# Attention scores and maxima issued in bursts, with one ring of PSUM banks for scores and items

## The chip, the cores and the metric

The kernel runs on one core of one Trainium2 chip. The metric is the time of one execution on the device in microseconds (us); the median of three timed runs is given. A core has a matrix engine (TensorE, PE in the profile, with its weight loads as PEld), a vector engine (VectorE, DVE), an engine for functions (ScalarE, ACT), a general one (GpSimd, POOL) and one that issues transfers (SyncE, SP). Each works through its own list of instructions in order; semaphores tie the lists together. Matmul results land in PSUM, eight banks of 128 x 512 fp32 numbers.

## The reference, cut to what matters

The whole is a gated cross-attention block with a mixture of experts behind it. The change is in the attention alone. For each of 8 batches, a cross-attention over a context and then a self-attention, each with 16 heads of 16 numbers, 512 queries and 512 keys, width 256:

```
def _mha(x, ctx, mask, qw, qb, kw, kb, vw, vb):
    q = _split_heads(x @ qw + qb)
    k = _split_heads(ctx @ kw + kb)
    v = _split_heads(ctx @ vw + vb)
    scores = jnp.einsum('bqhd,bkhd->bhqk', q, k) / np.sqrt(D // H).astype(np.float32)
    if mask is not None:
        scores = scores + mask
    probs = jax.nn.softmax(scores, axis=-1)
    out = jnp.einsum('bhqk,bkhd->bqhd', probs, v)
    return out.reshape(x.shape[0], x.shape[1], D)
...
ca = _mha(input_tensor, ctx_tensor, ctx_attn_mask, cq_w, cq_b, ck_w, ck_b, cv_w, cv_b)
x = _self_output(ca, input_tensor, co_w, co_b, co_g, co_be)
sa = _mha(x, x, None, sq_w, sq_b, sk_w, sk_b, sv_w, sv_b)
x = _self_output(sa, x, so_w, so_b, so_g, so_be)
```

`_self_output` is a product with a weight, the residual and a layer norm. All products are kept to fp32 accuracy by splitting each factor into a high and a low part and adding three products.

## The kernel before, in words

**Units.** The attention is cut into 16 units, one for each batch and each of the two attentions, in the order c0 c1 c2 c3 s0 c4 s1 c5 s2 c6 s3 c7 s4 s5 s6 s7 (c cross, s self). `run` (L279) calls `start`, then `period` for each unit, then `end`, on every engine's list. While the scores of unit u are worked on, the projections of unit u+1 and the closing of unit u-1 are woven in.

**Scores and maxima.** A unit has 64 score matmuls, each 128 keys x 512 queries of one head (`score`, L1008 to L1016), and 64 matmuls for the maxima, each 128 queries x 512 keys of one head (`maximum`, L992 to L1006). Both use 50 or 52 rows of the array: an even head lies in rows 0 to 63, an odd head in rows 64 to 127. VectorE reduces each block of maxima from PSUM (`reduce_max`, L813 to L820); 16 of them are a group of four heads, which is turned (L829), split by GpSimd (item max0 to max3), and laid by two DMAs into the rows of the queries, so that the score matmul subtracts the maximum itself. ScalarE takes the exponential of each score block from PSUM (L754) into one of eight buffers. Four heads' values times probabilities are then summed in the bank OUT by `values` (L1018, matmul at L1027: eight records each). The maxima run 34 ahead of the scores (`LEAD`), so the second half of a unit works on the maxima of the next one; the first of these waits for its keys and queries (L995 to L999), which SP lays in place by DMA (`keep_parts`, `load_stack`, lines up to L416).

**Items.** An item is one bank's worth of other work: `in` (transposes of the input), `k`, `q`, `v` (projections), `at` (transposes of the summed output ev, L976), `tb` (transposes of the normalised output), `o` (output projection). `in`, `tb`, `at` are four transposes; `k`, `q` are six matmuls of 512 columns, `v`, `o` twelve of 256. A name with > belongs to unit u+1, >> to u+2, < to u-1. ScalarE takes `in`, `tb`, `k`, `q` out of PSUM into one of three staging buffers (L662, L664), from which GpSimd makes the high and low parts, and takes `v` out directly (L679); VectorE takes out `at` (reciprocal L782, product L784) and `o` (sum with the residual, L795).

**Order on TensorE.** A period has 32 slots. A slot is two scores, two maxima, and then either an item (even slots, `PERIOD_ITEMS`) or the values of the scores of two slots earlier (odd slots). Every wait is in the list of the engine that waits: a score waits for the exponential that used its bank last, a maximum for the reduce that used its bank last, an item for the eviction of the item ahead of it.

**Banks.** Three for scores, three for maxima, one for OUT, one for the items (`SCORE_BANKS, MAX_BANKS, MISC_BANKS = 3, 3, 1`).

**The other lists.** ScalarE does the two exponentials of a slot, with the last slot's item behind the first one, and the copy of OUT into ev at slots 2, 10, 18, 26. VectorE does the last slot's item, then the slot's two reduces, then steps of the moments of the sums and of the inputs at listed slots (`SUM_MOMENTS`, `X_MOMENTS`). GpSimd works through `POOL_ITEMS` in order; `finish` is the layer norm's close of the unit before. SP works through its own list of loads and stores (L439 on).

Of the kernel before, what the change touches and what calls it, by code (L numbers as in the profile page):

```python
# [11 lines left out]
AX = mybir.AxisListType  # L12
# [27 lines left out]
SCORE_BANKS, MAX_BANKS, MISC_BANKS = 3, 3, 1  # L40
SLOTS = NG * 2 * QT
# [52 lines left out]
def in_turn(slots, places):  # L94

    n, s = 0, 0
    turned = []
    for names in slots:
        turned.append([])
        for name in names:  # L100
            stage = None
            if kind_of(name) in STAGED:
                stage = s % STAGES
                s += 1
            turned[-1].append((name, n % places, stage))
            n += 1
    return turned


def period_banks(before, after, after2):  # L110

    return in_turn([[name for name in PERIOD_ITEMS.get(s, ()) if present(name, before, after, after2)]
                    for s in range(SLOTS)], MISC_BANKS)


def start_banks():
    return in_turn([START_ITEMS], 4)[0]


def end_banks():  # L120
    return in_turn([END_ITEMS], MISC_BANKS)[0]
# [53 lines left out]
def attention_phase(nc, ctx, A, scratch):  # L175
# [55 lines left out]
    SCORE, MAXIMA, OUT, MISC = 0, SCORE_BANKS, SCORE_BANKS + MAX_BANKS, SCORE_BANKS + MAX_BANKS + 1  # L231
    START_BANKS = (MISC, SCORE, SCORE + 1, SCORE + 2)
# [45 lines left out]

    def run(eng, start, period, end):  # L279
# [18 lines left out]
    def score_bank(e, par):  # L298
        return SCORE + (e + par * 64) % SCORE_BANKS

    def max_bank(m, par):
        return MAXIMA + (m + par * 64) % MAX_BANKS

    def last_in_bank(n, par, banks):

        if n >= banks:
            return n - banks
        return max(k for k in range(64 - banks, 64)
                   if (k + (1 - par) * 64 - n - par * 64) % banks == 0) - 64

    def max_place(m):

# [11 lines left out]
    def finish(pool, u, cross):  # L324
        root(pool, 1, t_var, t_root, u + 1)
        for qt in range(QT):
            pool.tensor_scalar(sum_tok[:, qt], sum_tok[:, qt], mv[:, 1, qt, 0:1],  # L327
                               rstd[:, 1, qt:qt + 1], ALU.subtract, ALU.mult) \
                .then_inc(t_normed, 1)
        pool.wait_ge(t_normed, u * QT + QT)  # L330
# [38 lines left out]
    with nc.Block() as block:  # L369
# [163 lines left out]
        def _(pool):  # L533
# [7 lines left out]
            def item(name, stage, u, cross, b):  # L541
                kind = kind_of(name)
                n = int(name[-1]) if name[-1].isdigit() else 0
# [39 lines left out]
                elif kind == "finish":  # L583
                    finish(pool, u, cross)
# [21 lines left out]
            def start(now, after):  # L606
                places = {name: stage for name, _, stage in start_banks()}
# [7 lines left out]
                for name in ("in0", "in1", "k0", "q0", "k1", "q1"):  # L615
                    item(name, places[name], 0, *now)
                low_of_weights(range(3, 8))
                pool.wait_ge(rows_folded, 2)
                for name in ("resid", "max0", ">in0", ">in1", ">ctx0", ">ctx1", ">resid", "max1"):
                    if name[0] == ">":  # L620
                        item(name.strip(">"), places.get(name), 1, *after)
# [1778 lines left out]
```

## Time and profile before

| what | us |
|---|---|
| timed, three runs | 1879.8 to 1888.86, median 1882.13 |
| the profiled execution, its span (it records no time outside of it) | 1894.1 |
| TensorE (PE) busy in the span | 1741.6 |
| VectorE (DVE) busy | 1447.1 |
| ScalarE (ACT) busy | 1213.3 |
| GpSimd (POOL) busy | 1166.6 |

The attention takes about the first half of the span; GELU and experts follow. Times in the rows below are microseconds from the start of the span. "L819" is a line of the kernel before. PE's matmuls are pipelined, so the duration of one overlaps the next; what a step costs is read from start to start. The text in brackets behind a row is the idle time of that engine before it, and what ended it; "issue" is a wait for which the profile shows no releaser.

### The profile page before, as it was taken

What the parts mean: (1) busy time and instruction counts of PE and PEld (TensorE: products, weight loads), DVE (VectorE), ACT (ScalarE), POOL (GpSimd) and SP (SyncE); (2) the same over time, 40 slices, a digit from 0 to 9 for tenths busy, and PEclk for the clock granted to TensorE, in tenths of its full rate; (3) what the DMA queues carried; (4) which work ended last, traced back from release to release, by engine and by line L of the source; (5) the groups of instructions that cost most, each with busy time, mean ns of one, the idle gap of its engine ahead of it and who ended that gap; (6) DMA issues with size and microseconds to landing.
All of it is one profiled execution on the core that took longest, in us unless ns stands there. A gap on an engine that the chain in (4) does not pass through costs nothing. (4 is left out here: it accounts for less than half of the span.)

```text
span 1894.1 us, 35132 instructions
## 1 busy us (share of the span) xinstructions
PE 1741.6 (92%) x11784; PEld 1271.4 (67%) x11784; DVE 1447.1 (76%) x2810; ACT 1213.3 (64%) x2256; POOL 1166.6 (62%) x1062
## 2 busy tenths in 40 slices
PE   3999999999999999999987998946999999999995
PEld 2455555555555555555535888846999999999995
DVE  4888787887877888888843889876777777877873
ACT  2377677776776777777775454524777776777773
POOL 5457456674565744555445565655778767777775
PEclk8799999999999999999989999977999999999998
DMA  6645655556654565654515567555767776777772
GB/s 173 141 114 108 134 131 128 125 100 133 139 118 116 106 136 130 130 117 106 113 65 194 191 246 265 190 197 198 226 212 225 234 227 201 249 214 223 237 223 40
DMA packets 132904, 310.38 MB, mean 164 GB/s; under 512 B 16858, under 2 KB 55386, under 8 KB 132468
## 3 DMA queue, kind: packets, MB, share of 16 engines
q1 hardware_dynamic: 117844, 287.31, 54.1%
q0 software_dynamic: 13440, 17.93, 4.8%
q10 hardware_dynamic: 1440, 2.89, 0.5%
q8 instruction: 94, 1.54, 0.4%
q14 instruction: 86, 0.70, 0.1%
HBM read 198.46 MB, written 109.35 MB: 163 GB/s over the span
## 5 line engine op out<-in xcount | busy, mean ns | idle before, releaser
L819 DVE TENSOR_REDUCE nz<-ps 128x1 f32<-128x512 f32 x1024 | 650.2, 683 | 175.0 <-PE ps L1005 173.0
L754 ACT ACTIVATE spare<-ps 128x512 f32<-128x512 f32 x1024 | 571.4, 601 | 265.7 <-PE ps L1015 261.2
L2025 POOL TENSOR_TENSOR kq<-slices_f,kq 128x256 fp32r<-128x256 f32 x224 | 297.6, 1448 | 104.3 <-ACT kq L2083 99.3
L1015 PEld LDWEIGHTS ps<-kq 52*128 52x128 f32 x1024 | 102.5, 185 | 284.2 <-ACT spare L754 192.0
L1005 PE MATMUL ps<-kq 50*128 50x512 f32 x1024 | 264.4, 445 | 19.2 <-DMA kq<-parts_kept 10.5
L1015 PE MATMUL ps<-kq 52*128 52x512 f32 x1024 | 270.9, 504 | 8.1 <-ACT spare L754 6.7
L1027 PE MATMUL ps<-spare,vaug 128*32 128x512 f32 x2048 | 277.1, 613 | 0.0
L1005 PEld LDWEIGHTS ps<-kq 50*128 50x128 f32 x1024 | 194.7, 309 | 38.9 <-issue 20.9
L1938 DVE TENSOR_TENSOR slices_f<-ps_f,slices_f 128x256 f32<-128x256 f32 x224 | 94.0, 420 | 120.9 <-ACT slices_f L2075 99.4
L2182 PE MATMUL ps_f<-kq 128*128 128x256 f32 x896 | 179.9, 284 | 5.9 <-DVE kq L1902 5.9
L2016 POOL DMA_INDIRECT out<-x_tok,targets x72 | 140.6, 1953 | 65.6 <-DMA out<-x_tok,targets 52.7
L2182 PEld LDWEIGHTS ps_f<-kq 128*128 128x128 f32 x896 | 145.3, 189 | 6.7 <-DVE kq L1902 6.7
L2075 ACT ACTIVATE slices_f<-ps_f 128x256 f32<-128x256 f32 x224 | 85.2, 380 | 82.8 <-PE ps_f L2182 82.0
L2182 PE MATMUL ps_f<-kq,we_hi 128*128 128x256 f32 x448 | 130.0, 290 | 7.7 <-DVE we_lo L1902 5.8
L1902 DVE TENSOR_TENSOR kq<-we_raw,kq 128x1792 fp32r<-128x1792 f32 x60 | 134.0, 2234 | 1.8 <-ACT kq L2062 1.6
L1902 DVE TENSOR_TENSOR we_lo<-we_raw,we_hi 128x1792 fp32r<-128x1792 f32 x57 | 133.2, 2337 | 0.4
L2182 PE MATMUL ps_f<-kq,we_lo 128*128 128x256 f32 x448 | 126.8, 283 | 0.0
L2182 PE MATMUL ps_f<-x_lo,kq 128*128 128x256 f32 x448 | 126.0, 281 | 0.0
L2182 PE MATMUL ps_f<-x_lo,we_hi 128*128 128x256 f32 x448 | 125.8, 281 | 0.0
L2083 ACT ACTIVATE kq<-slices_f 128x256 fp32r<-128x256 f32 x224 | 92.7, 414 | 44.5 <-DVE slices_f L1938 44.5
L2228 PE MATMUL ps_f<-kq 128*128 128x256 f32 x756 | 108.2, 282 | 2.9 <-POOL kq L2025 2.9
L1592 PE MATMUL ps_f<-kq 128*128 128x512 f32 x384 | 102.9, 404 | 8.2 <-DVE kq L1389 6.6
(258 smaller groups left out, 3945.9 us busy)
## 6 DMA issues: line engine op xcount, KB each, us to landing
we_raw<-in_experts_w SPq DMA_DIRECT2D x120, 896.0 KB, 5.0
kq<-parts_kept SPq DMA_DIRECT2D x384, 128.0 KB, 4.6
xs<-zeros SPq DMA_DIRECT2D x64, 518.0 KB, 7.3
parts_kept<-parts SPq DMA_DIRECT2D x64, 512.0 KB, 4.2
x_raw<-xs SPq DMA_DIRECT2D x32, 259.0 KB
maxima<-nsplit SPq DMA_DIRECT2D x64, 128.0 KB, 3.5
x<-sum_tok SPq DMA_DIRECT2D x16, 512.0 KB, 2.7
x_tok<-x SPq DMA_DIRECT2D x16, 512.0 KB, 4.0
```

The costliest lines, as they stand in the source:

```text
L754: act.activation(probs[:, e % 8], ps[:, score_bank(e, par)], ACT.Exp, scale=SCALE).then_inc(exp_made, 1)
L819: dve.tensor_reduce(nz[:, g % 2, place:place + 1], ps[:, max_bank(m, par)], AX.X, ALU.max, negate=True).then_inc(max_made, 1)
L1005: pe.matmul(ps[:, max_bank(m, par)], queries[:, qt], kst[block, par, pair, :], start=True, stop=True).then_inc(max_mm, 1)
L1015: pe.matmul(ps[:, score_bank(e, par)], kst[block, par, pair, kt * P:(kt + 1) * P], qst[block, par, pair, :], start=True, stop=True).then_i ...
L1027: ins = pe.matmul(ps[32 * j:32 * j + 32, OUT], vaug[:, par, kt, G * g + j], probs[:, (4 * kt + j) % 8], start=kt == 0, stop=kt == QT - 1, ...
L1592: ins = pe.matmul(out, l_, r_, start=n == 0, stop=n == len(terms) - 1)
L1902: dve.tensor_tensor(w_lo[n % 2][:, c], w_raw[:, c], w_hi[n % 2][:, c].bitcast(F32), ALU.subtract).then_inc(wlo_made, 1)
L1938: dve.tensor_tensor(u_f[:, pq % UPS], ps[:, slot_banks[q][0], GR:2 * GR], silu[:, pq % UPS], ALU.mult).then_inc(u_made, 1)
L2016: pool.indirect_dma_start(out=scratch["out"], in_=eo[:, n % 2, t], in_offset=None, out_offset=bass.IndirectOffsetOnAxis(ap=targets[:, n % ...
L2025: pool.tensor_tensor(u_lo[:, it], u_f[:, pq % UPS], u_hi[:, it].bitcast(F32), ALU.subtract).then_inc(ulo_made, 1)
L2182: ins = pe.matmul(ps[:, slot_banks[q][0], c * GR:(c + 1) * GR], left, right, start=m == 0, stop=m == len(terms) - 1)
L2228: ins = pe.matmul(ps[:, OUT_BANK + GT * k + t, 0:D], left, right, start=it == 0 and m == 0, stop=it == KI - 1 and m == len(terms) - 1)
```

## The change

The period is now eight blocks of eight scores and eight maxima. A block is three bursts with a gap behind each: burst 0 has scores 0, 1, 2, burst 1 has 3, 4, 5, burst 2 has 6, 7, each with as many maxima, in the order written out below. The gap behind burst 0 holds the values of the block before's second half, the gap behind burst 1 the two items of the block, the gap behind burst 2 the values of the block's first half. Where a burst has three, a score and a maximum stand side by side; to have them in different halves of the array, the two maxima at places 4 and 5 of eight change places (`max_place`).

The banks are three for a ring that scores and items take in turn, in TensorE's order (`places`), four for the maxima, one for OUT. A score or item waits until what stood three places ahead of it in the ring has been taken out of PSUM (`bank_of`, `frees`). The three staging buffers go round in the same way over the unit's border (`stage_of`); before, each period began with a wait for all. The items at the start have three banks instead of four.

VectorE and ScalarE do their items behind the three reduces or exponentials of burst 1. VectorE's moments are put at bursts. GpSimd's order is new, with `finish` cut into `scaled` and `shifted`. In the last unit the GELU weights' copies on ScalarE are put at other places.

The diff, cut to its core:

```diff
-SCORE_BANKS, MAX_BANKS, MISC_BANKS = 3, 3, 1
-SLOTS = NG * 2 * QT
+RING_BANKS, MAX_BANKS = 3, 4
+BLOCK_OF = ((0, 1, 2), (3, 4, 5), (6, 7))
+BLOCKS, BURSTS = H * QT // 8, 3 * H * QT // 8
...
-PERIOD_ITEMS = {0: [">k0"], 2: [">q0"], 4: ["<at3"], 6: ["<tb1"], 8: [">k1"], 10: ["<o0"],
-                12: ["<o1"], 14: [">q1"], 16: ["at0"], 18: [">v0"], 20: [">v1"], 22: ["at1"],
-                24: [">>in0"], 26: ["tb0"], 28: [">>in1"], 30: ["at2"]}
-X_MOMENTS = {7: 0, 8: 1, 9: 2, 10: 3, 11: 4}
-SUM_MOMENTS = {13: 0, 15: 1, 16: 2, 18: 3, 19: 4}
+BLOCK_ITEMS = ((">k0", ">q0"), ("<at3", ">k1"), ("<tb1", "at0"), ("<o0", "<o1"),
+               (">q1", ">v0"), ("at1", ">v1"), ("tb0", ">>in0"), ("at2", ">>in1"))
+X_MOMENTS = {5: (0,), 7: (1, 2), 8: (3,), 10: (4,)}
+SUM_MOMENTS = {12: (0,), 13: (1, 2), 14: (3,), 15: (4,)}
...
-POOL_ITEMS = [">k0", ">q0", "<tb1", "max2", ">k1", ">>norm", "max3", ">q1", "<finish", ">max0",
-              ">>ctx0", ">>ctx1", ">>in0", "tb0", ">>in1", ">>resid", ">max1"]
+POOL_ITEMS = [">k0", ">q0", "max2", ">k1", "<tb1", "max3", ">>norm", ">q1", "<scaled", ">max0",
+              ">>ctx0", ">>ctx1", "<shifted", "tb0", ">>in0", ">>in1", ">>resid", ">max1"]
...
-GELU_WEIGHT_SLOTS = (5, 6, 7, 8, 11, 13, 15, 17)
+GELU_WEIGHT_BURSTS = (5, 6, 7, 8, 9, 11, 12, 13)
...
+def places(units):
+
+    order = [(name.strip(">"), shifted(name, 0)) for name in START_ITEMS]
+    starting = len(order)
+    for u, now in enumerate(units):
...
+        for block, items in enumerate(BLOCK_ITEMS):
+            for burst, scores in enumerate(BLOCK_OF):
+                order += [(8 * block + e, u) for e in scores]
+                if burst == 1:
+                    order += [(name.strip("<>"), shifted(name, u)) for name in items
+                              if present(name, before, after, after2)]
+    order += [(name, len(units) - 1) for name in END_ITEMS]
+    bank, stage, held = {}, {}, []
+    for n, key in enumerate(order):
+        first = n < RING_BANKS or starting <= n < starting + RING_BANKS
+        bank[key] = (n % RING_BANKS, None if first else order[n - RING_BANKS])
+        if isinstance(key[0], str) and kind_of(key[0]) in STAGED:
+            stage[key] = (len(held) % STAGES, held[-STAGES] if len(held) >= STAGES else None)
+            held.append(key)
+    return bank, stage
...
-    def max_place(m):
-
+    def max_bank(u, n):
+        return MAXIMA + (u * 64 + n) % MAX_BANKS
+
+    def max_place(n):
+
+        m = n ^ 1 if n % 8 in (4, 5) else n
         return m // 16, m // 8 % 2, m // 2 % 4, m % 2
...
@@ in the period of ScalarE @@
+                for burst in range(BURSTS):
+                    block, part = burst // 3, burst % 3
+                    for e in (8 * block + k for k in BLOCK_OF[part]):
                         act.wait_ge(score_mm, u * 64 + e + 1)
...
+                        act.activation(probs[:, e % 8], ps[:, bank_of[e, u][0]], ACT.Exp,
                                        scale=SCALE).then_inc(exp_made, 1)
+                    if part == 0 and block % 2 == 0 and (block or before):
+                        outputs(u if block else u - 1, (block // 2 - 1) % NG)
+                    if part == 1:
+                        for name in BLOCK_ITEMS[block]:
+                            if present(name, before, after, after2):
+                                item(name.strip("<>"), *whose(name, u, now, before, after, after2))
...
@@ in the period of VectorE @@
+                for burst in range(BURSTS):
+                    block, part = burst // 3, burst % 3
+                    for m in (8 * block + k + LEAD for k in BLOCK_OF[part]):
                         if m < 64:
+                            reduce_max(u, m)
                         elif after:
+                            reduce_max(u + 1, m - 64)
+                    if before:
+                        for step in SUM_MOMENTS.get(burst, ()):
+                            sum_moments(dve, step, u - 1)
...
+                    if part == 1:
+                        for name in BLOCK_ITEMS[block]:
+                            if present(name, before, after, after2):
+                                item(name.strip("<>"), *whose(name, u, now, before, after, after2))
...
@@ score, and the period of TensorE @@
-                before = last_in_bank(e, par, SCORE_BANKS)
-                if positive(u * 64 + before + 1):
-                    pe.wait_ge(exp_made, u * 64 + before + 1)
+                bank, before = bank_of[e, u]
+                if before:
+                    pe.wait_ge(*frees(*before))
...
+                for block in range(BLOCKS):
+                    if block % 2 == 0:
+                        pe.wait_ge(nm_in, 64 * (u * NG + block // 2 + 1))
+                    (e0, m0), (e1, m1), (e2, m2) = of_burst(BLOCK_OF[0])
+                    score(u, e0, par)
+                    score(u, e1, par)
+                    highest(m0)
+                    highest(m1)
+                    score(u, e2, par)
+                    highest(m2)
+                    if block:
+                        values(u, (2 * block - 1) // QT, (2 * block - 1) % QT, par)
+                    elif before:
+                        values(u - 1, NG - 1, QT - 1, 1 - par)
+                    (e0, m0), (e1, m1), (e2, m2) = of_burst(BLOCK_OF[1])
+                    score(u, e0, par)
+                    highest(m0)
+                    score(u, e1, par)
+                    score(u, e2, par)
+                    highest(m1)
+                    highest(m2)
+                    for name in BLOCK_ITEMS[block]:
+                        if present(name, before, after, after2):
+                            item(name.strip("<>"), *whose(name, u, now, before, after, after2))
+                    (e0, m0), (e1, m1) = of_burst(BLOCK_OF[2])
+                    score(u, e0, par)
+                    score(u, e1, par)
+                    highest(m0)
+                    highest(m1)
+                    values(u, 2 * block // QT, 2 * block % QT, par)
```

## Rows read from the trace of the kernel before

**Rows 1.** The page's head: span and number of instructions.

```profile
span 1894.1 us, 35132 instructions
```

**Rows 2.** Stretches: us; busy PE, PEld, DVE, ACT, POOL; clock, DMA, GB/s.

```profile
126.04:886.57 760.53, 752.58 (x4684) 408.74 (x4680) 620.80 (x1195) 540.20 (x1014) 448.23 (x462) 0.99 0.58 123
536.52:598.37 61.85, 60.02 (x364) 31.97 (x360) 47.24 (x89) 41.65 (x78) 34.52 (x36) 0.94 0.55 114
656.07:714.87 58.80, 57.64 (x364) 31.42 (x360) 47.10 (x89) 41.54 (x78) 34.53 (x36) 1.00 0.56 119
772.10:829.34 57.24, 57.24 (x364) 31.30 (x360) 47.08 (x89) 41.54 (x78) 30.89 (x33) 1.00 0.58 121
569.24:576.07 6.83, 6.83 (x29) 3.10 (x28) 4.86 (x11) 3.85 (x7) 0.00 (x0) 0.50 0.89 134
```

**Rows 3.** Timeline of PE at 784: start, duration, line, operation, count, idle before.

```profile
783.83 0.55 PE L1005 MATMUL ps<-kq 50*128 50x512 f32 x2
784.31 0.66 PE L931 MATMUL ps<-ident,at_tok 128*128 128x128 f32 x4
784.90 0.50 PE L1015 MATMUL ps<-kq 52*128 52x512 f32 x2
785.24 0.40 PE L1005 MATMUL ps<-kq 50*128 50x512 f32 x2
785.57 1.06 PE L1027 MATMUL ps<-spare,vaug 128*32 128x512 f32 x8
...
787.23 0.50 PE L939 MATMUL ps<-a_hi,w_hi 128*128 128x512 f32 x1
...
788.49 0.40 PE L939 MATMUL ps<-a_hi,w_lo 128*128 128x512 f32 x1
788.82 0.51 PE L1015 MATMUL ps<-kq 52*128 52x512 f32 x2
```

**Rows 4.** Timeline of PE at 80, scores apart.

```profile
80.14 0.94 PE L1005 MATMUL ps<-kq 50*128 50x512 f32 x2
81.02 1.07 PE L1027 MATMUL ps<-spare,vaug 128*32 128x512 f32 x8
```

**Rows 5.** Timeline of all engines at 82, a score awaiting its bank.

```profile
82.01 0.50 PE L1015 MATMUL ps<-kq 52*128 52x512 f32 x2
...
82.35 0.40 PE L1005 MATMUL ps<-kq 50*128 50x512 f32 x2
...
82.55 1.09 ACT L754 ACTIVATE spare<-ps 128x512 f32<-128x512 f32 x2 [0.99 <-PE ps L1015]
82.59 0.40 PE L1015 MATMUL ps<-kq 52*128 52x512 f32 x1
82.78 0.69 DVE L819 TENSOR_REDUCE nz<-ps 128x1 f32<-128x512 f32 x1 [0.57 <-PE ps L1005]
...
83.20 0.50 PE L1015 MATMUL ps<-kq 52*128 52x512 f32 x1 [0.21 <-ACT spare L754]
```

**Rows 6.** Timeline of PE in unit 8, first maximum of unit 9.

```profile
567.33 0.62 PE L1005 MATMUL ps<-kq 50*128 50x512 f32 x2 [1.83 <-issue]
```

**Rows 7.** Timeline of POOL in unit 7, first and last of its run.

```profile
517.91 1.03 POOL L320 TENSOR_TENSOR rstd<-var_eps,neg_half 128x4 f32<-128x4 f32 x1 [6.31 <-DVE var_eps L348]
...
541.84 0.46 POOL L538 TENSOR_TENSOR nsplit<-nzt,nsplit 128x128 fp32r<-128x128 f32 x1
```

**Rows 8.** Groups of ACT in unit 12: busy us, mean ns, idle.

```profile
L662 ACT ACTIVATE staged<-ps 128x512 f32<-128x512 f32 x4 | 2.4, 594 | 0.0
```

**Rows 9.** Timeline of DVE at 402, reduces to the end of item at.

```profile
401.73 1.29 DVE L819 TENSOR_REDUCE nz<-ps 128x1 f32<-128x512 f32 x2 [0.38 <-PE ps L1005]
...
403.55 0.42 DVE L784 TENSOR_TENSOR at_tok<-ps,rden 128x256 f32<-128x256 f32 x1
```

**Rows 10.** Timeline of DVE at 517, the moments' gather.

```profile
517.20 0.14 DVE L344 COPY settled<-stats 128x1 f32<-128x1 f32 x1
...
517.74 1.28 DVE L819 TENSOR_REDUCE nz<-ps 128x1 f32<-128x512 f32 x2
```

More of the change, by code:

```diff
@@ L91, in present, with shifted @@
     return True
[L94 to L121, printed above, removed]
+def shifted(name, u):
+    return u + (2 if name.startswith(">>") else 1 if name.startswith(">") else
+                -1 if name.startswith("<") else 0)
+def places(units):
+    order = [(name.strip(">"), shifted(name, 0)) for name in START_ITEMS]
+    starting = len(order)
+    for u, now in enumerate(units):
+        before = units[u - 1] if u else None
+        after, after2 = (units[u + n] if u + n < len(units) else None for n in (1, 2))
+        for block, items in enumerate(BLOCK_ITEMS):
[13 more added lines that the diff above has]
+    return bank, stage
 def positive(count):
@@ L653, in _, with up @@
         def _(act):
-            held = {}
-            def up(ready, done, count, bank, stage, name, u, b, bias=None):
+            def up(ready, done, count, bank, name, u, bias=None):
+                stage, before = stage_of[name, u]
                 act.wait_ge(ready, count)
-                for s, freed in held[stage]:
-                    act.wait_ge(s, freed)
-                held[stage] = [staged_frees(name, u, b)]
+                if before:
+                    act.wait_ge(*staged_frees(*before))
                 if bias is None:
@@ L710, in start @@
                 act.wait_ge(cols_in, 16)
[L711 to L712 removed]
+                for name in START_ITEMS:
                     if name == "v0":
@@ L716, in start @@
                     if name[0] == ">":
-                        item(name[1:], START_BANKS[place], stage, 1, *after, 1)
+                        item(name[1:], 1, *after)
                     else:
-                        item(name, START_BANKS[place], stage, 0, *now, 0)
+                        item(name, 0, *now)
                 act.wait_ge(w_lo_dve, 2)
@@ L736, in end @@
                 outputs(u, NG - 1)
-                held.update({n: [] for n in range(STAGES)})
-                for name, place, stage in end_banks():
-                    item(name, MISC + place, stage, u, *now, u % 2)
+                for name in END_ITEMS:
+                    item(name, u, *now)
             def period(u, par, now, before, after, after2):
-                banks = period_banks(before, after, after2)
-                last = [(in_lo_made, (u + 2) * KD)] if after else []
-                held.update({n: list(last) for n in range(STAGES)})
-                late = []
-                for s in range(SLOTS):
-                    if s % 8 == 2 and (s > 8 or before):
-                        outputs(u if s > 8 else u - 1, (s // 8 - 1) % NG)
-                    for half in range(2):
-                        e = 2 * s + half
+                for burst in range(BURSTS):
+                    block, part = burst // 3, burst % 3
+                    for e in (8 * block + k for k in BLOCK_OF[part]):
                         act.wait_ge(score_mm, u * 64 + e + 1)
@@ L940, in product, with item @@
                 return ins
-            def item(name, bank, u, cross, b):
-                for s, count in taken[bank]:
-                    pe.wait_ge(s, count)
-                taken[bank] = [frees(name, u, b)]
+            def item(name, u, cross, b):
+                bank, before = bank_of[name, u]
+                if before:
+                    pe.wait_ge(*frees(*before))
                 kind, n = kind_of(name), int(name[-1])
@@ L1067, in end @@
                 values(u, NG - 1, QT - 1, u % 2)
-                for name, place, _ in end_banks():
-                    item(name, MISC + place, u, *now)
+                for name in END_ITEMS:
+                    item(name, u, *now)
             def period(u, par, now, before, after, after2):
-                last = [(at_norm, u * NG - 1)] if before else []
-                if u == 0:
-                    last.append((in_up, 2 * KD))
-                taken.update({MISC + n: list(last) for n in range(MISC_BANKS)})
@@ L1077, in period, with of_burst @@
[L1077 to L1096 removed]
+                def of_burst(scores):
+                    return [(8 * block + k, 8 * block + k + LEAD) for k in scores]
```

167 lines of the change are left out of this document (59 added, 108 removed).

## Prediction

> **What bounds the kernel now.** I read the page first. Its slices show TensorE busy in nine tenths and more nearly everywhere; the change touches the attention alone, so only that stage counts, and the span is 1894.1 us [rows 1]. Then I cut the attention by its sixteen units (one unit is 64 scores and 64 maxima) at the first score of each. The thirteen units 1 to 13 take 760.53 us. An undisturbed one takes 57.24 us with TensorE busy for all 57.24, VectorE for 47.08 and ScalarE for 41.54 [rows 2]. So TensorE's order sets the pace, and I took its timeline next, to see what a step costs from its start to the next one's start.
>
> A pair of scores takes 0.34, a pair of maxima 0.33 (785.24 to 785.57), a short item of four transposes 0.59, a long item 1.59 (787.23 to 788.82) [rows 3]. The values' eight matmuls take 0.99 (81.02 to 82.01) [rows 4, 5]. Before, a unit has 32 slots of 0.67, 16 values, 8 long and 8 short items: 21.4 + 15.8 + 12.7 + 4.7 = 54.6. The other 2.6 us are maxima that wait for VectorE to free one of three banks: at 783.83 such a pair takes 0.48 instead of 0.33 [rows 3].
>
> A second limit lies across units. In six of the thirteen (2, 4, 6, 8, 9, 10) the first maximum of the next unit waits for keys and queries that come by DMA; at 567.33 TensorE idled 1.83 us for it [rows 6], and after such a wait of unit 8 it ran at clock 0.50 (1.2 GHz) for 6.83 us [rows 2]. These units hold 760.53 - 13 x 57.24 = 16.4 us more. The chain to it begins at GpSimd, with the root behind the moments' gather, and runs without a gap to the split of the last maxima: 517.91 to 542.30, 24.4 us [rows 7]; then SP's loads and DMAs follow.
>
> **The change part by part.** I time one block (8 scores) from its first score S0, with S, M for score and maximum, I0 and I1 for its two items, V for values.
>
> *The bursts.* Burst 0 is S S, M M, S beside M, then V: 0.34 + 0.24 (82.35 to 82.59, maxima to a score behind them [rows 5]) + 0.33 = 0.91. A lone score with maxima behind it took 0.88 to the next V (80.14 to 81.02 [rows 4]); that row holds one maximum more, so I bound a score beside a maximum by 0.24 and 0.55, which puts the burst between 0.82 and 1.13, and take 0.91, a third pair like the others. Against three quarters of the old pairs this is even; the saving per block is one gap. The score and maximum of a burst lie in different row halves, as the pairs do now, so they should run together.
>
> *Four banks for maxima.* They take away the 2.6 us per unit; nothing else is then late there, since VectorE's reduces at 0.60 each stay within four banks.
>
> *Items behind each other.* The last matmul of a long item starts 0.33 before the next score (788.49 to 788.82) where inside the item steps are 0.23 [rows 3]. An item behind an item saves that 0.10 once a block; bounds 0 and 0.33.
>
> *The ring of three.* This is the part that costs. The order in the ring is S0 to S5, I0, I1, S6, S7: I0 needs S3's bank, I1 S4's, S6 S5's, S7 I0's and the next S0 I1's. None of this wait exists before, as items had their own bank.
> A score frees its bank 1.19 after its start: S at 82.01, exponential at 82.55, next score at 83.20, 0.65 after the exponential began [rows 5]. S3 starts at 0.91 + 0.99 = 1.90, so I0 at 3.09 (burst 1 alone would be over at 2.9). In blocks with the output's eviction, the even ones, it is 3.13. I1 follows after a long I0 at +1.49, after a short one at 3.58, when S4's exponential is out (exponentials come every 0.49: 1.09 for two [rows 5]).
> S7 waits until I0's result has left PSUM, and M6, M7 and V are queued behind S7 on TensorE.
> - Blocks 2 and 6 (tb, then a short item): ScalarE takes I0 after S3, S4 and S5: exponentials at 2.47, 2.97, 3.46, then the eviction, as long as an exponential (0.59 [rows 8]), from 3.95, free 0.65 later: 4.60. S6 was ready at 4.21.
> - Blocks 1, 5 and 7 (at): VectorE does six reduces first. M0's reduce starts 0.77 after S0 (82.01 to 82.78 [rows 5]); six are over at 0.77 + 0.61 + 4 x 0.60 + 0.68 = 4.46. These are the blocks with a finished group, so its transposition comes next, then reciprocal and product: 403.02 to 403.97, 0.95 [rows 9]. With 0.06 to the score behind it (0.65 less 0.59) the bank is free at 5.46. S6 was ready at 5.16 (block 7: 4.17). In block 5 the moments' gather lies between, 0.54 (517.20 to 517.74 [rows 10]): 6.00.
> - Blocks 0, 3, 4 (two long items): I0 leaves while I1 runs; nothing waits.
> A late S7 has lost its partner: 0.88 from it to V [rows 4] instead of 0.67.
>
> Block lengths (S7 + 0.88 + 0.99, or S6 + 0.67 + 0.99): 0: 7.87; 1: 7.33; 2: 6.47; 3: 7.81; 4: 7.86; 5: 7.87; 6: 6.47; 7: 7.33. Sum 59.0 against 57.24, so +1.8 per unit. Blocks 1, 5 and 7 hang on VectorE and don't care what the bursts cost; the other terms leave some 0.6 either way.
>
> The Trainium skill bears on this: "TensorEngine Tiling (Array Packing)", Tiling Modes, says that a change of tiling mode drains TensorE, and a block goes from eight such changes to six. The rows agree and give 0.09 (maxima to V 0.33, to a score 0.24) to 0.10 each; by the rule alone that would be 1.6 us a unit saved, where my sum lets it through only in blocks 0, 3 and 4, as in the others the bank is awaited anyway.
>
> *GpSimd's order, SP, ScalarE.* The closing of the sums is cut in two and its second half (4.8 us) goes behind the context's split, k1 ahead of tb1, max3 ahead of the norm. The run of 24.4 us keeps its length, and it ends as far into the next unit as before, since the root behind the gather in block 5 starts 18.5 us before the unit's end (536.52 - 517.91 = 18.6 now). The store on SP comes up to 4 us later, with only work behind it that waits for that run's end. Zero. The first maximum of the next unit, though, is reached 28.2 into the unit (7.87 + 7.33 + 6.47 + 6.15 + 0.34), now at the latest 567.33 - 1.83 - 536.52 = 29.0, so the DMA wait grows by 0.8 in six units: +5, bounds -16 and +10.
>
> *First and last units.* Units 0, 14 and 15 have fewer items, hence fewer waits: by the same count -2 and -1, and about -3 in unit 15, where the GELU weights are asked of ScalarE later. Together -6, bounds -12 and +5.
>
> **Sum.** 13 x 1.8 + 5 - 6 = +22. The sum is made on the profiled execution, 1894.1 us of span, 12.0 above the median of the three timed runs, 1882.1; I carry the difference over to the median: 1904.
>
> **The rivals.**
> 1. *Bank waits cost little, four banks and fewer gaps pay* (faster). For: 2.6 us of waits and the gaps go. Then S7 keeps its partner: blocks 7.87, 6.83, 5.87, 7.81, 7.86, 6.83, 5.87, 5.83, sum 54.8, -2.5 per unit: -32; the DMA wait then grows by 1.9 in six units, +11; ends -6: 1855. It is decided at VectorE: at must be out by 5.1 after S0 (4.1 in block 7). Against: six reduces alone last until 4.46.
> 2. *The longer unit gives the DMA chain its time back* (no change). The 16.4 us of waits and low clock vanish: 13 x 1.8 - 16 - 6 = +1: 1883. For: the chain of GpSimd, SP and DMA has a fixed length. Against: it begins at the gather, which moves along with the unit.
> 3. *Low clock after the new waits, or score and maximum not side by side* (slower still). Unit 8's 61.85 exceed 57.24 by 4.6, of which 1.8 is the idle time [rows 6] and 2.8 what the clock of 0.50 took after it [rows 2]. Should block 7's wait of 1.3 us bring this in every unit: 13 x 2.8 = +36: 1940. Against: unit 10 lost 1.6 to its wait and kept clock 1.00 [rows 2]. If the mixed pair ran in turn, 0.24 in eight blocks: +25, 1929.
> The Trainium skill says in "TensorE: Matmul & The Clock Gate", HAM oscillation, that waits between bursts put TensorE back to half clock; by it rival 3 gains, by unit 10's row it doesn't.
>
> **How the numbers follow.** My forecast has 0.60, its own range 1892 to 1916 (0.6 x 13 = 8 from the unit, the rest from DMA and ends). Rival 1 has 0.14, rival 2 0.13, rival 3 0.13. A measurement of this kernel can tell about 0.5%, 9.4 us: faster means under 1872.7, slower over 1891.5. Faster 0.13, slower 0.60 x 0.97 + 0.13 = 0.71, no change 0.16. 1876 to 1924 leaves out rival 1 and half of rival 3.
>
> **What would show it.** Right: a unit of about 59 us; S7 alone and late in blocks 1, 2, 5, 6, 7, started by VectorE's product or ScalarE's eviction; I0 some 0.2 behind burst 1; next to no maximum that waits for a bank; the idle before the first maximum of units 3, 5, 7, 9, 11 still there. Wrong: a unit under 57 us, S6 and S7 starting together in block 7, or no idle for the DMA.

## Result: 24 us slower, ratio 1.013

The changed kernel takes 1909.84 us (median of four runs, 1908.6 to 1912.13), the kernel before, run beside it, 1885.49. The ratio is 1.0131, with a 95% interval of 1.0107 to 1.0155. The page's head of after, with TensorE's row:

```profile
span 1906.7 us, 35135 instructions
PE 1721.4 (90%) x11784; PEld 1278.1 (67%) x11784; DVE 1431.8 (75%) x2810; ACT 1206.8 (63%) x2256; POOL 1166.8 (61%) x1062
```

Against [rows 1] the span grew by 12.6 us only. The first score of unit 15 starts 24.65 us later than in the trace of before. Unit 15 gives back 4.7: its last values start 20.0 later (1019.58 against 999.61). From there on the profiled execution of before took 894.4 us and that of after 887.1; how much of this is scatter between runs was not separated. So the two traces are compared by units. The stretches of after: units 1 to 13, unit 10, unit 11, and 7.2 us about the first maximum in unit 10 (columns as in [rows 2]):

```profile
125.20:913.42 788.22, 740.08 (x4684) 414.79 (x4680) 612.95 (x1195) 535.54 (x1014) 447.42 (x462) 0.98 0.55 119
674.28:737.98 63.70, 58.44 (x365) 32.01 (x362) 46.58 (x89) 41.22 (x78) 34.07 (x37) 0.95 0.51 110
737.98:795.74 57.76, 55.60 (x364) 31.67 (x360) 46.45 (x89) 41.14 (x78) 30.81 (x33) 1.00 0.57 122
704.20:711.40 7.20, 6.32 (x27) 1.98 (x29) 3.51 (x6) 1.83 (x4) 0.00 (x0) 0.54 0.65 144
```

Units 1 to 13 take 788.22 us against 760.53 [rows 2]: +27.7. But unit 11, in which nothing waits for DMA and the clock stays at 1.00, takes 57.76, only 0.52 more than the undisturbed 57.24 of before. 13 x 57.76 = 750.9, so 37.3 us of the 788.2 are disturbance, where before it was 16.4. The view of TensorE's waits in the same stretch says of what kind (line waited at, released by: us in total, times, longest). After:

```profile
PE ps L982 <- issue: 15.9, 7, 3.6
PE ps L992 <- DVE at_tok L762: 14.9, 26, 1.0
PE ps L917 <- ACT spare L738: 4.7, 26, 0.2
PE ps L909 <- ACT spare L738: 4.6, 26, 0.2
PE ps L982 <- DMA kq<-parts_kept: 3.5, 3, 1.5
```

and before, all there is:

```profile
PE ps L1005 <- issue: 7.8, 5, 2.4
```

L982 is the matmul of the maxima. Its two rows (one named "issue", one with the DMA named) are the first maximum of a unit, which waits for that unit's keys and queries: 19.4 us in ten units, against 7.8 in five. L992 is the score, waiting for VectorE's product; L909 and L917 are items that wait for an exponential. These three are the new waits for banks, 24.2 us together, and yet a unit is only 0.52 longer, as a gap per block and the waits of maxima (2.6 us a unit before) are gone. No row has a maximum that waits for VectorE.

Nearly all the rest of the 37.3 is the clock. In units 1 to 13 of after it was granted at 0.50 (1.2 GHz) for 30.7 us in seven stretches, which costs up to half of that, 15.4; in before for 17.1 us in three, 8.5. In after, five of the seven go with a wait for keys and queries (2.05 to 3.65 us of idle time, units 2, 4, 6, 8, 10). Two follow a wait of S7 in block 7, at the end of units 4 and 6; in the other eleven units the clock stayed at 1.00 there. PE at the end of unit 4, and the stretch behind the wait (columns as above):

```profile
368.74 0.50 PE L992 MATMUL ps<-kq 52*128 52x512 f32 x1 [0.80 <-DVE at_tok L762]
369.40 1.91 PE L1004 MATMUL ps<-spare,vaug 128*32 128x512 f32 x8
369.60:372.80 3.20, 3.20 (x14) 0.83 (x6) 1.53 (x3) 1.00 (x3) 3.20 (x3) 0.50 0.00 0
```

How a wait of the new ring looks, block 7 of unit 11, all engines (start, duration, engine, line, operation, idle before and who ended it):

```profile
792.40 0.68 DVE L797 TENSOR_REDUCE nz<-ps 128x1 f32<-128x512 f32 x1
...
792.78 0.50 PE L992 MATMUL ps<-kq 52*128 52x512 f32 x1
...
793.11 0.41 DVE L807 STREAM_TRANSPOSE nzt<-nz 128x128 f32<-128x128 f32 x1
793.37 0.20 DVE L760 RECIPROCAL rden<-ps 128x16 f32<-128x16 f32 x1
...
793.60 0.42 DVE L762 TENSOR_TENSOR at_tok<-ps,rden 128x256 f32<-128x256 f32 x1
...
794.07 0.50 PE L992 MATMUL ps<-kq 52*128 52x512 f32 x1 [0.79 <-DVE at_tok L762]
...
794.17 0.64 PE L982 MATMUL ps<-kq 50*128 50x512 f32 x2
...
794.75 0.64 PE L1004 MATMUL ps<-spare,vaug 128*32 128x512 f32 x4
```

S6 starts at 792.78. S7 needs the bank of item at2, and VectorE first ends its sixth reduce, turns, takes reciprocals and multiplies until 794.02. S7 starts at 794.07, and 0.68 later the values.

And the other wait, PE in unit 10:

```profile
705.08 0.81 PE L982 MATMUL ps<-kq 50*128 50x512 f32 x2 [3.05 <-issue]
```

TensorE idles 3.05 us and then runs at half clock, 1.2 GHz: the fourth stretch above has a mean granted clock of 0.54.

### The profile page after: what moved, and what is told of

Its sections match the earlier page's. It is cut to its first block and busy times, and to the rows that moved or that the text cites. A ratio compares the mean times of both kernels' runs of the same rounds, so it can differ in the third digit from the quotient of the medians.

```text
span 1906.7 us, 35135 instructions
## 1 busy us (share of the span) xinstructions
PE 1721.4 (90%) x11784; PEld 1278.1 (67%) x11784; DVE 1431.8 (75%) x2810; ACT 1206.8 (63%) x2256; POOL 1166.8 (61%) x1062
## 5 line engine op out<-in xcount | busy, mean ns | idle before, releaser
L797 DVE TENSOR_REDUCE nz<-ps 128x1 f32<-128x512 f32 x1024 | 637.3, 682 | 202.6 <-PE ps L982 201.4
L738 ACT ACTIVATE spare<-ps 128x512 f32<-128x512 f32 x1024 | 545.5, 601 | 212.0 <-PE ps L992 211.9
L992 PE MATMUL ps<-kq 52*128 52x512 f32 x1024 | 329.1, 471 | 19.1 <-DVE at_tok L762 16.0
L982 PE MATMUL ps<-kq 50*128 50x512 f32 x1024 | 313.5, 464 | 30.9 <-issue 15.9
L992 PEld LDWEIGHTS ps<-kq 52*128 52x128 f32 x1024 | 142.2, 190 | 289.2 <-ACT spare L738 124.2
L982 PEld LDWEIGHTS ps<-kq 50*128 50x128 f32 x1024 | 211.4, 308 | 43.3 <-issue 33.6
L2172 PE MATMUL ps_f<-kq 128*128 128x256 f32 x896 | 179.8, 284 | 5.9 <-DVE kq L1892 5.9
L2006 POOL DMA_INDIRECT out<-x_tok,targets x72 | 127.7, 1774 | 45.4 <-DMA out<-x_tok,targets 29.3
L530 POOL CAST parts<-staged 128x512 fp32r<-128x512 f32 x64 | 39.2, 613 | 181.6 <-ACT staged L656 145.5
L530 POOL CAST nsplit<-nzt 128x128 fp32r<-128x128 f32 x64 | 18.8, 294 | 150.1 <-DVE nzt L807 141.5
```

The source lines that it names most:

```text
L738: act.activation(probs[:, e % 8], ps[:, bank_of[e, u][0]], ACT.Exp, scale=SCALE).then_inc(exp_made, 1)
L797: dve.tensor_reduce(nz[:, g % 2, place:place + 1], ps[:, max_bank(u, m)], AX.X, ALU.max, negate=True).then_inc(max_made, 1)
L982: pe.matmul(ps[:, max_bank(u, m)], queries[:, qt], kst[block, u % 2, pair, :], start=True, stop=True).then_inc(max_mm, 1)
L992: pe.matmul(ps[:, bank], kst[block, par, pair, kt * P:(kt + 1) * P], qst[block, par, pair, :], start=True, stop=True).then_inc(score_mm, 1)
L2006: pool.indirect_dma_start(out=scratch["out"], in_=eo[:, n % 2, t], in_offset=None, out_offset=bass.IndirectOffsetOnAxis(ap=targets[:, n % ...
L2172: ins = pe.matmul(ps[:, slot_banks[q][0], c * GR:(c + 1) * GR], left, right, start=m == 0, stop=m == len(terms) - 1)
```

## Experiments

Theory A, formed from these rows: the ring of three costs half a microsecond a unit, some 7 us in all, and the other 17 to 20 are a longer wait for keys and queries. Theory B is the forecast as written: 1.8 a unit and +5. The kernel before was timed beside each group of runs: 1885.7, 1887.5, 1883.5 and 1889.8 us in the four groups, so times of different groups can differ by some us without a cause in the kernel.

### Loads left out, in both kernels

```
 def load_stack(u, par, kq, mt):
+    if u > 1:
+        return
...
-    pe.wait_ge(k_in, 96 * (2 * u + m // 32 + 1))
+    pe.wait_ge(k_in, 96 * (2 * u + m // 32 + 1) if u < 2 else 384)
```

(the same for the queries, and for what else counts these loads.)

> The kernel after, where from unit 2 on the keys and queries are no longer loaded into the stacks and no maximum waits for them (scores are those of units 0 and 1 again; every other step stays). It removes the DMA wait and the half clock behind it. Theory A (the ring of three costs only about 0.5 us a unit, and some 20 of the 24 us that were lost are a longer wait for keys and queries): the idle and clock losses of units 1 to 13, 37 us by the trace, go, so about 1873, every unit about 57.8 us, and 4 to 8 us above the same cut made in the kernel before. Theory B (the forecast as written: the ring costs 1.8 us a unit, the wait 5): unit about 59, time about 1888, and 17 or more above the kernel before with the same cut.

> The kernel before with the same cut: keys and queries not loaded from unit 2 on, no maximum waits for them. Its idle and clock losses are 16 us by the trace: about 1869 by both theories, each unit about 57.2 us. What tells the theories apart is the distance to the kernel after with this cut: 4 to 8 us by A, 17 or more by B.

Measured: 1881.81 and 1874.80 us. The distance is 7.0, as A had it. Units 1 to 13 of after without loads:

```profile
125.04:879.07 754.03, 725.45 (x4684) 412.80 (x4680) 613.36 (x1195) 535.13 (x1014) 447.87 (x462) 1.00 0.20 70
```

and of before without loads:

```profile
124.42:868.51 744.09, 743.98 (x4685) 406.88 (x4681) 620.92 (x1195) 540.05 (x1014) 447.77 (x462) 1.00 0.20 71
```

The clock is 1.00 in both, an undisturbed unit 57.81 and 57.20. The loads are worth 1909.8 - 1881.8 = 28.0 us in after and 1885.7 - 1874.8 = 10.9 in before. So the 24 us split into 7.0 for the order and banks and 17.1 for the wait with the half clock behind it; by the units of the traces the 27.7 split into 9.9 and 17.8. Thirteen times 0.61, the difference of two undisturbed units, is 7.9; single units of after are longer even without loads, one of them (unit 13, 58.67) by half clock behind S7's wait. Both times lie 6 to 9 above what was expected. In the traces units 1 to 13 got shorter by 34.2 and 16.4 us, nearly all that was counted as disturbance, so what the times lack lies outside these units or in the scatter of runs.

### Four banks for scores and items, three for maxima

```
-RING_BANKS, MAX_BANKS = 3, 4
+RING_BANKS, MAX_BANKS = 4, 3
```

> The kernel after with four banks for scores and items and three for maxima. By both theories the waits of S7 for the item's bank go: an undisturbed unit falls from 57.8 to about 55. Theory A1 (keys and queries come at the end of a loop: gather in block 5, GpSimd, SP, DMA, the first maximum of the next unit in block 3, the gather again, with a length that the waits of S7 don't enter): the wait for keys and queries grows by what the units gain, time 1905 within 6. Rival A2 (the wait is a fixed sum that stays at 37 us): 13 x 2.7 less, about 1875. Rival A3 (three banks make the maxima wait as they did in the kernel before, 2.6 us a unit): undisturbed unit stays at 57 or above.

Measured: 1910.40 us; units 1 to 13 take 785.47, hardly less than the 788.22 of after. The waits of S7 are gone, and three banks are enough for the maxima in the new bursts. All that the view of TensorE's waits has left in units 1 to 13:

```profile
PE ps L982 <- issue: 34.8, 12, 4.6
PE ps L917 <- POOL a_lo L532: 3.9, 5, 0.8
```

The wait for keys and queries rose from 19.4 to 34.8 us and took the gain back, as A1 had it. A1's reason is a loop, which the chain cut below tests. Queries land a fixed chain (GpSimd, SP, DMA) behind the gather in block 5 of the unit before; the first maximum in block 3 waits for them; and the next gather follows that maximum through blocks 4 and 5. What is saved in blocks 6 to 2 is not in the loop: TensorE only arrives earlier at the same wait.

### One operation of the chain moved

```
-POOL_ITEMS = [">k0", ">q0", "max2", ... ">>in1", ">>resid", ">max1"]
+POOL_ITEMS = [">k0", ">q0", ">resid", "max2", ... ">>in1", ">max1"]
```

> The kernel after with one GpSimd operation moved: the addition of the bias row to the residual (2.4 us a unit) goes from ahead of the last maxima's split to behind the split of the next unit's first queries. Nothing else changes. Theory A (the chain of GpSimd, SP and DMA to keys and queries ends last in 11 of 13 units): queries land 2.4 us earlier into units 2, 4, 6, 8, 10 and 1.0 to 1.5 in the odd ones, 13 to 20 us less in all, about 1893. Rival (the wait is set by the DMA engines or by SP's queue, not by where GpSimd ends): queries land at the same place, time within 4 of 1910.

Measured: 1886.87 us, 23 less than after (13 to 20 were expected), with nothing changed on TensorE. GpSimd about the start of unit 8 in after:

```profile
554.98 1.29 POOL L532 TENSOR_TENSOR a_lo<-staged,a_hi 128x512 fp32r<-128x512 f32 x1
556.22 2.41 POOL L576 TENSOR_TENSOR x_tok<-x_tok,row_co_b 128x1024 f32<-128x1024 f32 x1
558.57 0.29 POOL L530 CAST nsplit<-nzt 128x128 fp32r<-128x128 f32 x1
```

and with the move:

```profile
538.61 1.28 POOL L532 TENSOR_TENSOR a_lo<-staged,a_hi 128x512 fp32r<-128x512 f32 x1
539.83 0.28 POOL L530 CAST nsplit<-nzt 128x128 fp32r<-128x128 f32 x1
```

The last maxima's split follows the inputs' split directly. In unit 8 the queries land 26.9 us into the unit instead of 29.7, and the maximum due at 27.6 no longer waits. Over units 2 to 10 they land 1.5 to 5.2 us earlier, in six of nine by more than the operation's 2.4; what adds the rest was not separated.

### The chain cut in two places, on three kernels

The move above, and on SP (on after with four and three banks, on after as it is, and on before). `load_inputs` does `load_x` and `load_ctx`, which stood at the start of the period until now:

```
+    load_inputs(u + 3)
     keep_maxima(u + 1, 1)
-    load_maxima(u + 1, 1 - par, 1)
...
     keep_parts(u + 1, 1, 0)
+    load_maxima(u, par, 1)
     load_stack(u + 1, 1 - par, 0, 0)
```

> The kernel after with four banks for scores and items and three for maxima, and with the chain to keys and queries shortened in two places: the bias addition on GpSimd goes behind the next unit's first queries, and on SP the loads of a unit's inputs go ahead of the store of the last maxima, whose loads go behind the stores of keys and queries. Theory A1 (the four-three kernel gained nothing because the loop through GpSimd, SP, DMA and the first maximum holds the unit at 60): queries land 20 to 23 into the unit, ahead of the first maximum at 26.2; every unit 55.4, about 1850. Rival (four-three gained nothing because of its own maxima): units stay at 57.5 or more, time 1880 or more.

> The kernel after, banks as they are (three and four), with the same two cuts of the chain. By A1 no maximum waits for keys and queries, every unit is 57.8 us as where the loads were left out: 1878 to 1884, and the distance to the four-three kernel with the same cuts is 13 x 2.4, some 30 us. Rival: if DMA itself ends last, queries land no earlier than with the bias addition moved alone (26 to 29 in even units), and the time stays at 1887.

> The kernel before with the same two cuts of the chain. By A1 its 16 us of waits go: units of 57.2, 1871 to 1877, and 5 to 9 below the kernel after with the same cuts. Rival (the change made the chain as such longer, and the kernel before hardly waits): 1881 or more.

Measured: 1850.43, 1883.34 and 1882.10 us. With four and three banks, the stretch of units 1 to 13:

```profile
127.42:855.74 728.32, 724.51 (x4685) 430.64 (x4682) 616.93 (x1195) 535.82 (x1015) 446.18 (x461) 1.00 0.59 128
```

and all that the view of TensorE's waits has for it, the inputs' split that the first query item needs:

```profile
PE ps L922 <- POOL a_lo L537: 3.8, 5, 0.8
```

An undisturbed unit takes 55.4 us. Queries land 24.6 to 27.0 us into units 2 to 13, later than the 20 to 23 expected, but ahead of the first maximum. The same banks that gained nothing without the cut now gain 33 us on the kernel with three and four. **This kernel beats both**: ratio to the kernel before 0.9813, interval 0.9764 to 0.9861, which leaves open whether it is by more than 2%. With the banks of the change, units 1 to 13 take 754.04 us, to 0.01 what they take without the loads. The kernel before missed its expectation by 5 us: the rows of maxima now land just too late for score 16 in every unit, as its TensorE waits show,

```profile
PE ps L1020 <- DMA kq<-maxima: 4.1, 13, 0.6
```

(another place for the cut was not tried there), and the pair of 1883.3 and 1882.1 does not say what the change costs; the pair without loads does.

What the second cut does is seen in the DMA issues (KB each, median us to landing), in after from 126 to 886 us (up to the middle of unit 13):

```profile
parts_kept<-parts SPq DMA_DIRECT2D x51, 512.0 KB, 5.1
```

and in units 1 to 13 of the kernel with four and three banks:

```profile
parts_kept<-parts SPq DMA_DIRECT2D x52, 512.0 KB, 2.8
```

The first two of a unit's four stores of keys and queries had stood behind up to a megabyte of inputs: in units 1 to 13 each took 4.7 to 7.4 us to land in after, and 2.7 to 3.6 in the kernel with the cut. With GpSimd's operation moved alone, the median of all four is 3.8. The Trainium skill says in "DMA: Bandwidth & Descriptors", Two DMAs through the same engine are not ordered, that descriptors within one queue of a DMA engine start in order; these rows agree with it.

### Scores and maxima in the same half of the rows

```
-        m = n ^ 1 if n % 8 in (4, 5) else n
+        m = n
```

(without loads, as in the first experiment.)

> The kernel after without loads of keys and queries from unit 2 on (as in the run with that cut), and with the order of maxima 4 and 5 of each eight not exchanged, so that the lone score and the lone maximum of a burst lie in the same half of the rows. Theory A (in different halves they run side by side, in the same half one after the other at 0.24 us each): two such pairs in eight blocks, which reach the unit's length in blocks 0, 2, 3, 4 and 6 and hardly in 1, 5 and 7, where VectorE's product is awaited: some 2.4 us a unit more, 1915. Rival (the mixed pair never ran side by side): no difference, 1882.

Measured: 1918.67 us, 37 more than with the exchange. An undisturbed unit takes 59.70 instead of 57.81: 0.23 to 0.34 more in all blocks but 5. Thirteen times 1.89 is 24.6 of the 37 us; what the rest is was not traced in full. Score 2 and the maximum beside it in block 0 of unit 11, with the exchange:

```profile
705.37 0.40 PE L994 MATMUL ps<-kq 52*128 52x512 f32 x1
705.37 0.39 PE L984 MATMUL ps<-kq 50*128 50x512 f32 x1
```

and without it, in block 1 of the same unit:

```profile
739.33 0.40 PE L994 MATMUL ps<-kq 52*128 52x512 f32 x1
739.57 0.40 PE L984 MATMUL ps<-kq 50*128 50x512 f32 x1
```

Over units 1 to 13 the two mixed pairs of a block start at most 0.02 us apart with the exchange; without it the maximum starts 0.24 behind score 2 and 0.34 behind score 3 (medians). So the mixed pairs of the change do run side by side, and the third rival's second half is out. The Trainium skill says in "TensorEngine Tiling (Array Packing)", Key Properties, that different tiles can load and multiply in parallel; the run agrees.

### Items of blocks 1, 5 and 7 in the other order

```
-... ("<at3", ">k1") ... ("at1", ">v1") ... ("at2", ">>in1")
+... (">k1", "<at3") ... (">v1", "at1") ... (">>in1", "at2")
```

(on the kernel with the chain cut, 1883.3 us.)

> The kernel after with the chain to keys and queries cut in two places as before (1883 us, units of 57.8) and with the two items of blocks 1, 5 and 7 in the other order, so that the bank that S7 takes over is no longer the one that VectorE's product reads. Theory A (S7 in these blocks waits for VectorE, which does six reduces first): S7 comes 0.8 us earlier in block 7 (4.64 instead of 5.45), some 0.65 in block 5, 0.1 in block 1; unit 56.2, about 1863. Rival (S7 waits there for the exponentials, as TensorE's order alone sets it): blocks keep 7.11, 7.66 and 7.11, time 1883.

Measured: 1863.41 us, and 736.41 for units 1 to 13 instead of 754.04. Blocks 1, 5, 7 take 7.17, 7.08, 6.21 instead of 7.11, 7.66, 7.11. Block 7 in PE's timeline:

```profile
747.67 0.66 PE L914 MATMUL ps<-ident,x_tok 128*128 128x128 f32 x4
748.16 0.65 PE L959 MATMUL ps<-ident,ev 128*128 128x128 f32 x4
748.75 0.89 PE L997 MATMUL ps<-kq 52*128 52x512 f32 x2
749.24 0.63 PE L987 MATMUL ps<-kq 50*128 50x512 f32 x2
749.80 1.07 PE L1009 MATMUL ps<-spare,vaug 128*32 128x512 f32 x8
```

The two scores stand in one row again, S7 0.4 behind S6 instead of 1.29. What S7 waited for was VectorE, in blocks 5 and 7. In block 1 there was little to gain: S7 stood only 0.30 behind S6 there.

### GpSimd's order of before

(`tb0` and `>>in0` stay in the order of after.)

```
-... ">q0", "max2", ">k1", "<tb1", "max3", ">>norm", ">q1", "<scaled", ">max0", ">>ctx0", ">>ctx1", "<shifted", ...
+... ">q0", "<tb1", "max2", ">k1", ">>norm", "max3", ">q1", "<scaled", "<shifted", ">max0", ">>ctx0", ">>ctx1", ...
```

> The kernel after with GpSimd's order of the kernel before: the closing of the sums in one piece ahead of the context's split, the attention's second transposed half ahead of the third maxima, the norm ahead of the fourth. Theory A (the longer DMA wait comes from the shorter stretch between the gather and the unit's end and from the earlier first maximum, not from GpSimd's order): queries land at the same place within 0.5 us, 1910 within 5. Rival (the new order on GpSimd made the chain late): the waits fall to those of the kernel before, about 1893.

Measured: 1956.16 us, 46 more than after; the expectation fell, and the rival with it, as the sign is the other one. GpSimd in unit 8 of this run:

```profile
586.06 0.61 POOL L530 CAST c_hi<-staged 128x512 fp32r<-128x512 f32 x1 [9.23 <-ACT staged L654]
586.75 1.28 POOL L532 TENSOR_TENSOR c_lo<-staged,c_hi 128x512 fp32r<-128x512 f32 x1
587.97 0.29 POOL L530 CAST nsplit<-nzt 128x128 fp32r<-128x128 f32 x1
```

In the new bursts tb1 is evicted late, and GpSimd waits 9.23 us for it with the third maxima behind it: their split ends 22.4 us into the unit, not 13.7. SP has the store of these maxima ahead of the loads of the queries, so the queries go out at 22.9 and land at 29.7 to 31.6. GpSimd's new order is no side matter: without it the change would have cost 70 us.

### Two more steps on the best kernel

On the four-three kernel with the cut chain, first `"<shifted"` behind `">>in1"` on GpSimd; then also the store of the sums on SP from ahead of `load_inputs` to behind `load_maxima(u, par, 1)`.

> The four-three kernel with the cut chain (1850 us) and one more step moved on GpSimd: the second half of the closing of the sums goes behind the splits of the unit after next's inputs. In that kernel the first query item of a unit with context behind it waits 0.78 us for the split of the inputs (block 0 takes 8.95 instead of 7.95 in five units). By theory A that goes: 1845. Rival (the keys' split is then late and keys and queries with it): 1850 or more.

> The last kernel (four-three, chain cut, second half of the closing behind the inputs' splits; 1906 us) with one step more on SP: the store of the closed sums, which waits for that second half, no longer stands ahead of the inputs' loads and of the store of the last maxima but behind the loads of these maxima. Theory A (the 1906 come from SP: what scores of block 2 wait for was queued behind a store that waits for GpSimd): blocks 1 and 2 fall from 10.0 and 7.9 back to 6.9 and 6.0, block 0 stays at 7.95, about 1845. Rival (GpSimd's last maxima are too late by themselves): blocks 1 and 2 keep 2 us or more of waits, 1875 or more.

Measured: 1906.00 and 1877.96 us; both are worse than 1850, and the 1845 expected of each by theory A missed. In the first, scores wait at the start of block 2 (which counts in block 1) for the rows of maxima; TensorE's waits in units 1 to 13:

```profile
PE ps L997 <- DMA kq<-maxima: 39.1, 12, 4.4
```

SP's own waits in the same stretch say why:

```profile
SPq L359 <- POOL sum_tok L329: 123.2, 12, 10.4
```

The store of the sums waits for the operation that was moved back, and the store of the last maxima is queued behind it. With the store moved, blocks 1 and 2 are back at 6.9 to 7.1 and 6.0 in units 3 to 12; units 2 and 13 keep 10.7 and 10.3 in block 1, as there the store stayed in its old place. So the queue was the cause. But the 512 KB now stand among the loads of keys and queries, and TensorE's waits in units 1 to 13 are:

```profile
PE ps L1000 <- DMA kq<-maxima: 8.0, 4, 3.7
PE ps L990 <- issue: 7.3, 6, 2.0
```

The second row is the first maximum again. Queries land 26.9 to 29.4 us into units 2 to 13, instead of 24.6 to 27.0. Block 0 did fall to 7.95, as expected; at 1.0 us in five units that is worth 5 us, and each way there cost more.

## Why the prediction came out, and where it was wrong

Forecast 1904, measured 1909.84: sign and size came out, but by two mis-sized terms that nearly cancel, which is luck. The forecast was 23 for thirteen units, 5 for the DMA wait and -6 for the ends, together 22. Up to the last values of unit 15 the traces have 6.8 for thirteen undisturbed units, 20.9 for waits and low clock, and -7.7 for the ends, together 20.0.

**The ring's positions were right.** S3 at 1.90, S6 at 5.15, 4.25 and 4.16 in blocks 1, 2 and 7, S7 at 5.45, 4.64, 5.99 and 5.45 in blocks 1, 2, 5 and 7 (medians of units 1 to 13); the forecast had 1.90, 5.16, 4.21, 4.17 and 5.46, 4.60, 6.00, 5.46. The kernel with four-three banks shows that these waits are the ring's, and the one with swapped items that VectorE's product ends them in blocks 5 and 7; for ScalarE's eviction in blocks 2 and 6 the positions alone speak.

**"0.88 from it to V instead of 0.67" was the wrong step in the unit.** A lone S7 needs 0.67 to the values, the same as with its partner (0.68 in the timeline above). The row taken for it [rows 4] held a wait of its own, which these two rows of before beside it would have shown:

```profile
79.73 1.88 DVE L819 TENSOR_REDUCE nz<-ps 128x1 f32<-128x512 f32 x3 [0.38 <-PE ps L1005]
...
80.14 0.64 PEld L1005 LDWEIGHTS ps<-kq 50*128 50x128 f32 x2
```

VectorE was working off three reduces in a row, and its first ended at 80.42; the second maximum starts at 80.48, and the pair takes 0.94 where the pair behind a lone score in after takes 0.64 (794.17). The 0.21 too much, in five blocks, is 1.0 us a unit; another 0.24 is blocks 0, 3 and 4, where the terms taken at their longer ends gave 23.54 and measure 23.30. So +0.52 a unit and not +1.8: 13 x 0.52 = 7, where the sum had 23, and the unit of about 59 us that was to show the forecast right is one of 57.76.

**"It ends as far into the next unit as before" was the wrong step in the DMA wait.** The run of GpSimd did keep its 24 us [rows 7], but the distance from its start to the unit's end fell from 18.6 to 17.8 us; the last maxima's split ends at 2.97 instead of 1.95 in most odd units and unit 12, at 6.50 instead of 5.76 in the other even ones, and the stores of keys go out up to 1.8 later. The first maximum was due at 27.6, not 28.2. Both ends moved against each other, ten units wait instead of five (the prediction counted six, but unit 9 of before holds no such wait), and the clock falls behind the longer waits. The term was +5 with an upper bound of +10; it measures 17 by the timed runs without loads. By the two traces waits and low clock together took 20.9, of which 3.4 are the two stretches of half clock behind S7's waits.

**GpSimd's order at zero** missed what the order is for: kept as it was beside the new bursts, it would have cost 46 us. The step looked at the length of the run of [rows 7] and not at tb1, whose eviction the new items place late.

**First and last units** were put at -6; up to the start of unit 15 they gave -3.0, and up to its last values -7.7.

**The rivals.** The first (faster) needed S7 with its partner and failed on VectorE, as its point of decision said; its unit of 54.8 is nearly what four-three banks reach, 55.4. The second (the chain gets its time back) is the reverse of what happened, because the gather moves with the unit's end. Of the third, the half clock after the bank waits was put at 36 us, in every unit; it came in two of thirteen (4 and 6, after 0.80 and 1.05 us of idle time) and cost 3.4. Unit 11 has S7's 0.79 in block 7 and a clock of 1.00, so as long a wait goes either way, and no run here shows what decides. After the waits for keys and queries it came in five units of ten. The Trainium skill's rule that waits between bursts put TensorE back to half clock ("TensorE: Matmul & The Clock Gate", HAM oscillation) so holds here for some waits of either kind.

## What to carry to other kernels

Where work for the next unit is prepared by other engines, look for the loop: from which step of this unit to which step of the next, and shorten only what lies in it; here the same change of banks was worth nothing while the loop bound and 33 us once it didn't. An edit of 2.4 us on an engine that is 61% busy was worth 23 us. And a duration taken from a row as a price must first be freed of waits that the row itself holds: look at what the other engines did at that moment.

## What the runs showed of the hardware

- A score of 52 rows and a maximum of 50, in different halves, start within 0.02 us of each other; in the same half the second starts 0.24 or 0.34 later, which made the kernel 37 us slower.
- A lone score with two maxima behind it is no slower to what follows than a pair: 0.68 to the values, 0.67 with the pair.
- Idle times of 0.8 us on TensorE at the end of a unit left the granted clock at 1.00 in eleven units of after; in two, 0.80 and 1.05 us of idle time were followed by half clock, as was one of 3.05 elsewhere. Without loads the mean clock of units 1 to 13 was 1.00, in after 0.98.
- A store of 512 KB landed in 4.7 to 7.4 us where up to 1 MB of loads had been issued ahead of it, and in 2.7 to 3.6 where these had gone earlier.
